# A decoder layer of four sequences: eight unread matmuls ahead of the transposes of the second normalised rows

**Profiler page.** How to read it: one execution, slowest core, us unless ns; L and a number is a source line. 1 busy time by engine, 2 the same in 40 slices (tenths; PEclk the granted TensorE clock), 3 DMA queues, 4 the chain that set the end, 5 groups by cost and what they waited for, 6 DMA issues and landing times.

```text
span 410.0 us, 6736 instructions
## 1 busy us (share of the span) xinstructions
PE 370.1 (90%) x2142; PEld 280.9 (69%) x2142; DVE 273.3 (67%) x674; ACT 197.8 (48%) x462; POOL 103.9 (25%) x124
## 2 busy tenths in 40 slices
PE   7979876996999999989999999979999998989992
PEld 6758853455887787367987786457887773768881
DVE  3859476598778942786888842987779532666563
ACT  3678034675136365792145466771263555024440
POOL 6040450117033112234041123151132122102222
PEclk9969889999899999995999999998999999999998
DMA  8800000000000000100000000100000000000000
GB/s 258 340 14 2 26 2 0 0 14 2 2 0 3 0 2 0 48 16 0 0 0 0 0 0 0 64 0 0 0 0 0 0 0 27 0 2 0 2 0 26
DMA packets 4025, 8.71 MB, mean 21 GB/s; under 512 B 731, under 2 KB 1704, under 8 KB 3624
## 3 DMA queue, kind: packets, MB, share of 16 engines
q1 hardware_dynamic: 4008, 8.49, 6.0%
HBM read 6.92 MB, written 1.05 MB: 19 GB/s over the span
## 4 chain that ended last, share of the span: by engine, by line
PE 55%; DVE 25%; issue 7%; ACT 7%; POOL 3%; DMA 1%; DVEq 1%; POOLq 0%; ACTq 0%; SPq 0%
PE moe_y L397 12%; PE moe L381 6%; PE moe L385 6%; PE moe L382 6%; DVE smax L1188 5%; DVE acc L1068 3%; PE front L493 2%; PE front L483 2%; PE front L498 2%; PE front L484 2%; POOL rstd L1366 2%; DVE stage L1021 2%; PE front L594 2%; DVE rsum L1215 2%; DVE qst L1179 2%
## 5 line engine op out<-in xcount | busy, mean ns | idle before, releaser
L1021 DVE SCALAR_TENSOR_TENSOR stage<-stage,moe 128x512 f32<-128x512 f32 x64 | 43.8, 684 | 45.2 <-ACT stage L734 45.2
L397 PEld LDWEIGHTS moe_y<-w2s,stage 128*128 128x128 f32 x512 | 65.4, 191 | 12.2 <-ACT stage L728 7.9
L1344 POOL TENSOR_TENSOR res<-stage,res 128x512 f32<-128x512 f32 x31 | 39.7, 1280 | 132.5 <-ACT stage L728 132.4
L734 ACT ACTIVATE stage<-moe 128x512 f32<-128x512 f32 x64 | 38.5, 602 | 68.4 <-PE moe L385 67.6
L397 PE MATMUL moe_y<-w2s,stage 128*128 128x128 f32 x512 | 68.1, 277 | 2.3 <-ACT stage L728 2.3
L381 PE MATMUL moe<-x2H,w1H 128*128 128x512 f32 x128 | 55.7, 435 | 1.8 <-DVE stage L1021 1.8
L728 ACT ACTIVATE stage<-moe_y,lg 128x128 f32<-128x128 f32 x124 | 35.3, 368 | 41.0 <-PE moe_y L397 31.2
L385 PE MATMUL moe<-x2L,w1H 128*128 128x512 f32 x128 | 52.7, 412 | 0.0
L382 PE MATMUL moe<-x2H,w1L 128*128 128x512 f32 x128 | 52.5, 410 | 0.0
L1026 DVE TENSOR_TENSOR stage<-stage,moe 128x512 f32<-128x512 f32 x64 | 44.0, 687 | 9.7 <-DVE stage L1021 6.9
L772 ACT ACTIVATE pr<-front 77x512 f32<-77x512 f32 x64 | 34.5, 592 | 12.3 <-PE front L484 12.1
(11 more groups left out here) (215 smaller groups left out, 646.1 us busy)
## 6 DMA issues: line engine op xcount, KB each, us to landing
stage<-w SPq DMA_DIRECT2D x1, 1024.0 KB, 6.8
stage<-v SPq DMA_DIRECT2D x1, 1024.0 KB, 8.9
w2s<-w SPq DMA_DIRECT2D x1, 1024.0 KB, 10.9
xt<-x_tok SPq DMA_DIRECT2D x4, 256.0 KB, 3.1
xf<-x_feat SPq DMA_DIRECT2D x1, 768.0 KB, 6.1
out<-res SPq DMA_DIRECT2D x3, 256.0 KB, 2.5
pr<-xs SPq DMA_DIRECT2D x4, 128.0 KB, 2.2
gz<-w_in SPq DMA_DIRECT2D x1, 321.0 KB, 3.0
```

What stands on the lines that cost most here:

```text
L397: mm = pe.matmul(Y[:, t * D:(t + 1) * D], mt_h[:, u % 3, t * P:(t + 1) * P], w2s[:, u, :], start=(u % FC == 0 and t == 0), stop=(u % FC == ...
L734: act.activation(mt_u[:, u % 2, :], M[2 * u % 3][:, :], ACT.Tanh).then_inc(done["tanh_m"], 1)
L1021: dve.scalar_tensor_tensor(mt_u[:, u % 2, :], mt_u[:, u % 2, :], 1.0, a[:, :], ALU.add, ALU.mult).then_inc(done["moe_u"], 1)
L1344: pool.tensor_tensor(res[2][:, :, :], ye[:, e % 2, :].rearrange("p (t d) -> p t d", t=NT), res[1 if e == 0 else 2][:, :, :], ALU.add).then ...
```

**Old kernel.**

- time, median of 3 runs: 407.73 us (407.55 to 410.08)
- time of the profiled execution: 411.83 us
- its span: 410.0 us
- mean granted TensorE clock: 0.958
- PE busy: 370.1 us, 90% of the span
- DVE / ACT / POOL busy: 273.3 / 197.8 / 103.9 us
- share of the chain that ended last: PE 55%, DVE 25%, issue 7%, ACT 7%

**Reference program.**

```python
def reference(x, ctx, ...):                      # x (4, 512, 128), ctx (4, 77, 128)
    x = layernorm(x + ssd_scan_block(x))         # in-projection, conv, silu, chunked scan, gate, W_out
    x = layernorm(x + cross_attention(x, ctx))   # 16 heads of 8, softmax over 77 keys, Wo
    xf = x.reshape(-1, 128)
    probs = softmax(xf @ router_w.T)             # top 2 of 8, renormalised into c
    for e in range(8):
        h = silu(xf @ w1[e].T) * (xf @ v1[e].T)  # 256 hidden
        out = out + h @ w2[e] * c[:, e:e + 1]
    return layernorm(x + out)
```

**Change tried.** One call of `keep_busy` is added in the loop, in front of `columns(m)`: eight matmuls into the bank `Y`, which the router's logits overwrite later. It comes after the last transposes of `xs` and ahead of the wait for the second normalised rows. The first `front` and the part after the loop are as they were.

```diff
                     b_by_tokens(b)
                     keep_busy(Y, 8)
                 if m is not None:
+                    keep_busy(Y, 8)
                     columns(m)
 
                 reach(pe, "bw_r", b, 6)
```

**Effect.** Change in run time: -0.49%.

Over 20 runs each the kernel took 407.38 us in the median (404.54 to 410.67) against 408.88 us before (405.56 to 413.09). The two medians are 1.5 us apart. The ratio is 0.9951 with a 95% interval of 0.9930 to 0.9973, which is 2.0 us (0.0049 x 408.88); it compares fast runs alone, and the profiled execution of before, at 411.83 us, was a slow one. The profiled execution took 407.08 us with a span of 405.3 us and a mean granted clock of 0.977.

What follows compares the result with a forecast made beforehand. TensorE was taken as bound by waits for VectorE's rows (2.0 us) and, in two passes, the logits' copy (1.6 us). The second pass loses 1.2 us less, about 1 us in the median: 406.7 us, range 404.2 to 408.6.

Steps and rivals of the forecast that it cites:

- The eight matmuls fit into the gap: In the wait for the normalised rows: eight matmuls at 0.24 us, 1.9 us, just fit 1.95 us; transposes start about unchanged.
- The second pass would lose about 1.2 us less: Transposes through twelve expert matmuls, second pass: if the clock stays up through the first wait, 1.2 us less than 10.2 us.
- The fall of the clock behind the second wait: Behind the wait for the logits' copy, unfilled by the change: the fall stays in most passes, an estimated 1.6 us each.
- the size of the gain: Over the timed runs, some 4 us under the profiled execution: only about 1 us of gain is left in the median.
- The low start: The time before the change from which the forecast started: a median of three runs, 407.73 us.
- The way to the other side: Fillers meet a low clock or overrun the gap; transposes start 0.2 to 1.6 us late per pass, about 409 us.

**Why the prediction was right, and why its gain was too small.**

- **The main cause of the gain is TensorE's clock in the stage behind the filled wait**, that is from the transposes of the normalised rows to the first scan matmuls behind the expert units. With the eight matmuls in the wait ahead of these transposes the mean granted clock was 0.9718 (20 runs) and 0.9712 (12 runs); without them it was 0.9595 and 0.9610 (23 and 29 runs). The same number of matmuls in the same place with 8 columns each left it at 0.9615 and 0.9606.
- **The times alone show this less sharply.** The full fillers gave ratios of 0.9951 (0.9930 to 0.9973), and 0.9973 (0.9945 to 1.0001) when run again; the narrow ones 0.9957 (0.9923 to 0.9992) and 0.9998 (0.9970 to 1.0026). But the time follows the clock. Of the 32 runs with the change 23 had a clock of 0.969 or more, which none of the 88 runs without full fillers had (the kernel before and the narrow matmuls, where the clock is on record), and the twelve with 0.976 or more took 405.8 us in the median. At an equal clock, 0.964 to 0.968, six runs with the change and 24 without took 408.0 us alike, so the eight instructions as such are worth nothing that can be seen here.
- **The eight matmuls fit into the gap: right.** The prediction set eight times 0.24 us against a wait of 1.95 us. From the last transposes ahead of the wait to those behind it the second pass took 2.61 us before and after.
- **The second pass would lose about 1.2 us less: right.** Its stage took 8.85 us instead of 10.18, as the clock was 1.00 through the wait, where it had fallen to a mean of 0.81.
- **The fall of the clock behind the second wait, the one for the copy that feeds the logits, would stay in most passes, at about 1.6 us each: right in kind, a little too dear.** It stayed in four of the six passes profiled with the change. These took 8.85 to 9.01 us against 7.69 us with both waits filled, so 1.2 to 1.3 us each. The estimate set the twelve expert matmuls at 0.24 us each, 2.9 us; at the full clock they took 3.16 us (188.40 to 191.56 in the second pass of the kernel before, profiled again). With both waits filled the kernel took 404.05 us at a ratio of 0.9889 (0.9844 to 0.9935), which shows what the change leaves behind.
- **The third pass gained too, and the sum had no term for it.** With the change the clock did not fall there in either trace, and the stage took 7.75 and 7.73 us; in the four traces with neither wait filled with full matmuls it took 8.85 to 9.02 us.
- **The step that failed is the size of the gain.** The prediction said that the timed runs were some 4 us under the profiled execution, "so part of this loss isn't in them, and only about 1 us of gain is left in the median". Measured were 1.5 us between the medians and 2.0 us by the ratio, at a median of 407.38 us, within the range of 404.2 to 408.6 but above the 406.7 that was named. The 4 us lay mostly elsewhere: the kernel before, profiled again, had a span of 406.3 us instead of 410.0, but its three stages still took 27.42 us instead of 28.10. Its first transposes came at 94.12 us instead of 97.20, so 3.1 of the 3.7 us lay ahead of the loop's first stage, where the change does nothing. The median of three runs was also low: 20 runs had 408.88 us, not 407.73. The low start and the small gain err in opposite directions, so it is in part luck that the time named came within 0.7 us.
- **What each stage loses is a matter of chance, and the change moves the odds.** Four traces with both waits empty, or with narrow matmuls in the first, gave sums of the three stages of 28.10, 27.42, 28.11 and 25.78 us, 27.35 in the mean; two with the change 25.61 and 25.68. The difference of 1.7 us lies between the 1.5 and 2.0 us measured, but six traces are few for such a scatter. All three stages of over 10 us (10.18, 10.66, 10.25) are among those with the first wait unfilled. The way to the first stage varies as well: it was reached at 94.12 to 97.71 us in the four traces and at 94.86 and 94.45 us in the two, and whether the change has a part in that isn't shown.
- **The way to the other side did not come with this change.** The fillers would have had to meet a low clock or overrun the gap; in the six profiled passes the transposes started when the rows were there. It is real all the same: with six full matmuls in the second wait alone they met a low clock in two of three passes, and the logits came 1.4 us late.
- The Trainium skill's page "TensorE: Matmul & The Clock Gate", Part 1, says that "the default state is throttled, and activity releases the throttle". The traces agree: in the six passes with the first wait filled the clock was 1.00 through that wait, and in all twelve passes with neither wait filled with full matmuls it fell once, in or behind one of the two.

**What to carry to other kernels.**

Where an engine with a clock that follows its work waits for others on a fixed path, unread work that just fits into the wait can pay for itself: first check, by the starts on each side of the wait, that nothing behind it moves. Fillers that meet a clock already low run long and can delay what they were to speed up, as the six in the second wait did by 1.4 us. Count what a low clock costs only in the stretch where TensorE is the limit, not by the time it spends at the low level. And where such falls are a matter of chance, take the price from many runs and several traces: a single comparison of an edit that left the clock as it was (the eight narrow matmuls) gave 0.9957 here with an interval that left out 1, and 0.9998 when run again.

**What the runs showed of the hardware that was not expected.**

A low clock can be nearly free. In one trace of the unchanged kernel the second pass had the clock at 0.50 from 184 to 186 us, and the stage, from the transposes of the normalised rows to the first scan matmuls behind the expert units, still took 7.74 us, as against 7.69 us at the full clock. Up to the logits the stage hangs on VectorE and ScalarE; the chain of waits of the kernel with the change shows it in its second pass (start us, us, what):

```profile
183.85 1.08 DVE dd L1124 x2
184.94 0.03 issue
184.97 0.69 DVE x2L L1227
185.66 0.02 issue
185.68 0.59 ACT rsum L752
186.28 0.14 issue
186.41 1.03 PE moe_y L404 x8
```

The same shows in the sum. With both waits filled the mean clock rose from 0.9595 to 0.9832, as an estimate about 19 us less at the low level of 1.2 GHz (2 x 0.0237 x 406 us), and the time fell by 1.11%, 4.6 us of 409.94. In the stages alone, from the traces: windows of 18, 25 and 30 us around the three had a clock of 0.91, 0.80 and 0.94 before and 1.00 with both waits filled, as an estimate 17 us less at the low level, and the stages took 5.0 us less (28.10 to 23.06). The Trainium skill's page "TensorE: Matmul & The Clock Gate", section "HAM oscillation", takes the cost of the low clock as half the time spent in it. For the 19 us that would be 9.6 us, an estimate by that page; the measured 4.6 us is about half of it. That the rest of the low time lay where TensorE waited for others is shown for the second pass above and argued for the others.

The same wait of the same kernel let the clock fall in one execution and not in another, and a fall lasted longer in one than in another: the first stage of the kernel before took 9.02 us in one trace and 10.66 us in the next, the second 10.18 and 7.74 us.
